# Second attention of a two-layer attention and feed-forward kernel: where VectorE's side work stands between the maxima, when the feed-forward runs, and how the softmax sums are inverted

**Profiler page.** One profiled execution on the slowest core, in us unless ns is written; L12 is line 12 of the kernel. 1 busy time (PEld: TensorE's weight loads), 2 busy tenths in 40 slices (PEclk: granted clock), 3 DMA queues, 4 the chain that ended last, 5 costly groups with the idle time before them and its releaser, 6 DMA issues.

```text
span 853.6 us, 11688 instructions
## 1 busy us (share of the span) xinstructions
PE 561.3 (66%) x4241; PEld 328.8 (39%) x4241; DVE 494.2 (58%) x1047; ACT 330.1 (39%) x490; POOL 226.8 (27%) x276
## 2 busy tenths in 40 slices
PE   3697809657846676703256686797669866797457
PEld 1475707556625555602032232252233422352124
DVE  2357752857613777422766967856888567751242
ACT  1112135654202555500024454446445474346323
POOL 2003133753670000245232044040222200040013
PEclk9898959888857998855558878797889998696659
DMA  8932090142225877322524034202240021002100
GB/s 248 293 102 84 31 304 21 35 103 74 87 104 113 186 195 156 106 68 52 109 49 82 8 97 111 47 2 65 53 112 7 25 41 40 1 2 65 33 6 25
DMA packets 95764, 71.34 MB, mean 84 GB/s; under 512 B 41738, under 2 KB 91036, under 8 KB 94556
## 3 DMA queue, kind: packets, MB, share of 16 engines
q1 hardware_dynamic: 90155, 58.80, 28.3%
q0 software_dynamic: 3504, 11.54, 4.2%
q10 hardware_dynamic: 2048, 0.27, 0.2%
HBM read 34.67 MB, written 27.26 MB: 73 GB/s over the span
## 4 chain that ended last, share of the span: by engine, by line
PE 36%; DVE 21%; issue 15%; POOL 11%; DMA 9%; ACT 5%; SPq 2%; ACTq 1%; DVEq 0%; POOLq 0%
PE ps L973 34%; DVE M L1673 4%; POOL sorted_scratch L741 4%; POOL RW L759 3%; DMA pv_scratch<-wqkvo 2%; DVE RS L1692 2%; DMA q_scratch<-RS 2%; DMA RS<-pv_scratch 2%; DVE acc L1647 1%; PE ps L985 1%; DVE stats L1301 1%; DVE mags L1387 1%; DVE RS L1314 1%; DVE RS L1566 1%; POOL RS L795 1%
## 5 line engine op out<-in xcount | busy, mean ns | idle before, releaser
L1673 DVE TENSOR_REDUCE M<-ps 128x2 f32<-128x512 f32 x256 | 163.7, 683 | 56.4 <-PE ps L973 55.9
L911 ACT ACTIVATE RW<-ps 128x1024 f32<-128x1024 f32 x128 | 128.2, 1025 | 148.2 <-PE ps L973 142.7
L973 PE MATMUL ps<-RS 128*128 128x128 f16 (+3 forms) x912 | 94.0, 266 | 45.5 <-DMA RS<-sorted_scratch 17.4
L973 PEld LDWEIGHTS ps<-RS 128*128 128x128 f16 (+1 forms) x912 | 81.6, 128 | 58.1 <-DVE RS L1571 18.5
L973 PE MATMUL ps<-RW,Vs 128*32 128x256 f32 x1024 | 89.3, 479 | 17.2 <-ACT wqkvo L922 9.0
L973 PE MATMUL ps<-RS,RW 48*128 48x256 bf16 (+1 forms) x448 | 57.2, 309 | 21.6 <-DVE M L1673 20.6
L664 POOL TENSOR_SCALAR var<-mv 128x4 f32<-128x4 f32 x16 | 4.0, 248 | 243.9 <-DVE mv L1306 236.6
L973 PE MATMUL ps<-tmp,xrow 48*128 48x256 bf16 x256 | 31.2, 327 | 53.8 <-DVE M L1673 40.3
L795 POOL TENSOR_TENSOR RS<-RS,RW 128x512 f16<-128x512 f32 x32 | 36.8, 1154 | 71.4 <-ACT RW L958 71.4
L759 POOL DMA_INDIRECT RW<-expert_scratch,pos x32 | 30.8, 963 | 91.5 <-DVE acc L1647 54.5
L973 PE MATMUL ps<-RW,RS 50*128 50x512 bf16 (+1 forms) x224 | 46.2, 424 | 11.0 <-DMA RW<-mlo 7.8
(11 more groups left out here) (215 smaller groups left out, 1009.8 us busy)
## 6 DMA issues: line engine op xcount, KB each, us to landing
sorted_scratch<-zero SPq DMA_DIRECT2D x1, 6144.0 KB, 19.9
expert_scratch<-RS SPq DMA_DIRECT2D x24, 256.0 KB, 2.8
RS<-pv_scratch SPq DMA_DIRECT2D x32, 128.0 KB
q_scratch<-RS SPq DMA_DIRECT2D x16, 192.0 KB, 4.5
RW<-in_wg SPq DMA_DIRECT2D x6, 384.0 KB, 6.1
RW<-in_wu SPq DMA_DIRECT2D x6, 384.0 KB, 6.4
RW<-in_w SPq DMA_DIRECT2D x3, 768.0 KB, 7.5
acc<-in_x SPq DMA_DIRECT2D x4, 512.0 KB, 8.1
```

The lines of the kernel that those rows point to most:

```text
L911: act.activation(PT[:, k, :, :].rearrange("p i k -> p (i k)"), tile("st", n, 2), ACT.Exp, scale=float(HD) ** -0.5)\
L973: return pe.matmul(out, lhsT, rhs, start=first, stop=last)
L1673: dve.tensor_reduce(M[:, 2 * p + kv // 2, at:at + 2], tile("smax", 2 * n + i).rearrange("p (a b) -> p a b", a=2), AX.X, ALU.max).then_inc( ...
```

**Old kernel.**

| | before |
|---|---|
| median of 3 runs | 854.26 us (853.74 to 854.5) |
| the profiled execution | 855.41 us, of which the span from first to last instruction is 853.6 us |
| TensorE busy | 561.3 us, 66% of the span |
| VectorE busy | 494.2 us, 58% |
| ScalarE busy | 330.1 us, 39%; the 128 exponentials of L911 are 128.2 us of it, 1025 ns each |
| GpSimd busy | 226.8 us, 27% |
| chain that ended last, by engine | PE 36%, DVE 21%, issue 15%, POOL 11%, DMA 9%, ACT 5% |

**Reference program.**

```python
def _L1_xattn_ref(query, key_value, Wq, bq, Wk, bk, Wv, bv, Wo, bo):
    # query, key_value: 16 batches x 128 channels x 256 positions
    q = einsum('oc,bct->bot', Wq, query) + bq[None, :, None]
    ...
    q = q * cos + _rotate_half(q) * sin      # 16 heads of 8 channels
    k = k * cos + _rotate_half(k) * sin      # 4 heads, each used by 4 query heads
    scores = einsum('bhqd,bhkd->bhqk', q, k) * scale
    attn = softmax(scores, axis=-1)
    out = einsum('bhqk,bhkd->bhqd', attn, v)
    return einsum('oc,bct->bot', Wo, out) + bo[None, :, None]

x = x + _L0_xattn_ref(_layernorm(x), mask, ctx, ctx, ...)
x = x + _L0_ffn_ref(_layernorm(x), ...)                    # 16 experts, two per row, and two shared ones
x = x + _L1_xattn_ref(_layernorm(x), ctx, ...)
x = x + _L1_ffn_ref(_layernorm(x), W_up, W_gate, W_down)   # silu(up) * gate, weights of three values
```

**Change tried.** The tables `attention` and `scores_at` are written anew, and some steps of work are done in another way. What each part does:

1. **Entry.** The fetches of group 1 no longer follow those of group 0: they come after the queries of group 0 are split. `combine` is one batch a piece, `rows2` one pair of batches a piece, with a semaphore for each half of the fetches. The queries of group 0 are copied from qsplit into QS by six DMAs on chip, without DRAM.
2. **Side work in pieces.** In a group the next group's `combine` stands one batch behind each `max` of step o = 1; the queries' VectorE part (now `q1r`) one batch a piece in steps 3 to 5; from the second group on GpSimd normalises xn3.
3. **Feed-forward one step on.** No `st` stands in steps 15, 16, 23 and 24, where feed-forward of groups 0 and 1 stands. The product of one `ffn` stands one piece behind its matmuls (`prod`). In the first group the scores never pause. Feed-forward of group 2 stands behind the last step, ahead of the last group's `nd` and `o1`.
4. **Sums.** SP copies the sums alone from U into a tile inv of 128 partitions x 64 columns; VectorE inverts that (`inv`), SP stores it in DRAM and reads it back repeated over the 8 rows as den. The numerators go from U to num on chip. The product num x den is GpSimd's. Rows of wo1 are loaded in another order to fit.

```diff
+def pauses(s):
+    g, o = divmod(s, SPG)
+    return o == SPG - 1 and 1 <= g <= NG - 2 or o == 0 and 2 <= g <= NG - 1
+
+def scores():
+    at, t = [], 0
+    for s in range(STEPS + 2):
+        room = 0 if pauses(s) else STEPS if s > STEPS else min(2, max(0, s - 2 - t))
+        at.append(list(range(t, min(t + room, STEPS))))
+        t += len(at[-1])
+    return at
...
-    among[LAST_ROUTED + 2] = [("combine", 0)]
-    among[LAST_ROUTED + 3] = [("rows2", 0)]
+    among[LAST_ROUTED + 1] = [("gather", 0)]
...
-    return p + [("q1", j) for j in range(GB)]
+    p += [("combine", 0), ("combine", 1), ("combine", 2), ("combine", 3), ("rows2", 0), ("q1", 0), ("q1", 1), ("q1r", 0), ("rows2", 1),
+          ("q1r", 1), ("q1", 2), ("q1", 3), ("q1r", 2), ("q1r", 3), ("gather", 1)]
+    return p
...
+        if o == 1:
+            for n in range(GB):
+                side[n] += [("combine", t + n)]
+            side[2] += [("rows2", t // 2)]
...
+    p += [("pv", 2 * STEPS - 2), ("pv", 2 * STEPS - 1), ("take", STEPS - 1), ("xt4", g - 1), ("ffn", e), ("ffn", e + 1), ("prod", e),
+          ("ffn", e + 2), ("prod", e + 1), ("o1", 2 * g), ("o1s", 2 * g), ("inv", 2 * g + 1)]
...
         @block.sync
...
+                if g == 0:
+
+                    for r, term in enumerate((0, 1, 2, 0, 1, 0)):
+                        at = 64 * i + HD * r
+                        sp.dma_start(QS[0][at:at + HD, p, :, :].rearrange("r h k -> r (h k)"), qsplit[:, j, term, :])\
+                            .then_inc(q_stacked[j], 16)
+                else:
+                    sp.dma_start(qd[n].rearrange("t p k -> p t k"), qsplit[:, j, :, :]).then_inc(q_stored[i], 16)
+                    if i:
+                        stacked_queries(n - 1)
+                        stacked_queries(n)
...
                 for q in range(KV):
-                    sp.dma_start(ud[t // KV, :, :, q, :, :].rearrange("i r h k -> r i (h k)"),
-                                 U[p][32 * q:32 * q + HD + 1, :, :, :].rearrange("r i h k -> r i (h k)")).then_inc(u_stored[p], 16)
-                sp.wait_ge(u_stored[p], 16 * KV * (g + 1))
+                    sp.dma_start(inv[32 * q:32 * q + 32, p, :], U[p][32 * q + HD:32 * q + HD + 1, :, :, :].rearrange("r h i k -> r (h i k)"))\
+                        .then_inc(sums_in[p], 16)
...
+                for q in range(KV):
+                    sp.dma_start(num[32 * q:32 * q + 32, 2 * p:2 * p + 2, :].rearrange("r i k -> r (i k)"),
+                                 U[p][32 * q:32 * q + HD, :, :, :].rearrange("r h i k -> r (h i k)")).then_inc(nd_in[p], 16)
+
+            def inverses(n):
+                g, p = divmod(n, PAIRS_C)
+                sp.wait_ge(den_inv, n + 1)
+                sp.dma_start(ud[n].rearrange("q h i (c k) -> (q h i c) k", k=64), inv[:, p, :]).then_inc(inv_stored, 16)
+                sp.wait_ge(inv_stored, 16 * (n + 1))
+                if g:
+                    sp.wait_ge(normed, 2 * (n - 2) + 2)
+                for q in range(KV):
+                    sp.dma_start(den[32 * q:32 * q + 32, 2 * p:2 * p + 2, :].rearrange("r i k -> r (i k)"),
+                                 ud[n, q].rearrange("(o h) i k -> o h (i k)", o=1).broadcast_to([HD, KV, 2 * T])).then_inc(nd_in[p], 16)
...
         @block.gpsimd
...
+            def rows2(n):
...
+                if n >= 2:
+                    pool.wait_ge(ln_rstd[0], NG + n + 1)
+                    normalise_pair(pool, n)
+
+            def nd(n):
+                g, p = divmod(n, 2)
+                pool.wait_ge(nd_in[p], 32 * KV * (g + 1))
+                for j in (2 * p, 2 * p + 1):
+                    pool.tensor_tensor(num[:, j, :], num[:, j, :], den[:, j, :], ALU.mult).then_inc(normed, 1)
...
         @block.scalar
...
-                        act.wait_ge(u_stored[p], 16 * KV * g)
+                        act.wait_ge(nd_in[p], 32 * KV * g)
+                        act.wait_ge(sums_in[p], 16 * KV * g)
...
         @block.vector
...
-            def nd(n):
-                g, p = divmod(n, 2)
-                dve.wait_ge(nd_in[p], 64 * (g + 1))
-                for i in range(2):
-                    j = 2 * p + i
-                    dve.reciprocal(den[:, j, :], den[:, j, :]).then_inc(den_inv, 1)
-                    dve.wait_ge(den_inv, 2 * n + i + 1)
-                    dve.tensor_tensor(num[:, j, :], num[:, j, :], den[:, j, :], ALU.mult).then_inc(normed, 1)
+            def inverses(n):
+                g, p = divmod(n, PAIRS_C)
+                dve.wait_ge(sums_in[p], 16 * KV * (g + 1))
+                dve.reciprocal(inv[:, p, :], inv[:, p, :]).then_inc(den_inv, 1)
```

More of the change, by code:

```diff
@@ L149, in attention @@
+def attention():
+    p, flushed, last = [], set(), -1
+    for s, steps in enumerate(scores()):
+        going, side = s < STEPS, around(s)
+        tiles = [(t, k) for t in steps for k in range(4)]
+        each = len(tiles) // 4
         for n in range(4):
@@ L153, in attention @@
                 p += [("max", KV * s + n)]
-            for t, k in steps[each * n:each * n + each]:
-                if t % SPG != 3 and t and k % 2 == 0:
+            for t, k in tiles[each * n:each * n + each]:
+                behind = t > 0 and t - 1 not in flushed
+                if behind and k % 2 == 0:
                     p += [("pv", 2 * (t - 1) + k // 2)]
                 p += [("st", 4 * t + k)]
-                if t % SPG != 3 and t and k == 2:
+                if behind and k == 2:
@@ L159, in attention @@
                     p += [("take", t - 1)]
[L160 to L168 removed]
+                last = t
@@ L169, in attention @@
+            if pauses(s) and n < 2 and last not in flushed:
+                p += [("pv", 2 * last + n)]
+                if n:
+                    p += [("take", last)]
+                    flushed.add(last)
+            p += side[n]
             if n == 2 and s % 2 == 0 and 0 < s <= STEPS:
                 p += [("stack", s // 2 - 1)]
-        if going and g + 1 < NG:
-            if o == 0:
-                p += [("combine", g + 1)]
-            if o == 1:
-                p += [("rows2", g + 1)]
-            if o == 2:
-                p += [("keys", g + 1)] + [("q1", GB * (g + 1) + j) for j in (0, 1)]
-            if o == 3:
-                p += [("q1", GB * (g + 1) + j) for j in (2, 3)]
@@ L194, in attention @@
+    p += [("prod", e + 2 * EB - 1), ("down4", g), ("down4s", g)]
     return p
@@ L635, in down4 @@
                 sp.dma_start(a["out"][GB * g:GB * g + GB].rearrange("b s d -> s b d"), acc[:, GB * g:GB * g + GB, :]).then_inc(stored, 16)
-            does = dict(at=at, kv1=kv1, down=down, evict=evict, keys=keys, q1=q1, take=take, down4=down4)
+            does = dict(at=at, kv1=kv1, down=down, evict=evict, keys=keys, q1r=q1, take=take, inv=inverses, down4s=down4)
             for what, *n in PIECES:
```

196 lines of the change are left out of this document (115 added, 81 removed).

**Estimate beforehand.** TensorE bounds the feed-forward pairs; VectorE is busiest (75.8%) in the other 26 steps. Entry -17.0, loop -41.2 and end -7.5 sum to -65.7: span 853.6 to 787.9, median 788.6 us; own range 768 to 812, wider 760 to 822.

**Outcome.** Faster: a run takes 4.5% less time than it did.

The changed kernel takes 817.18 us (median; 812.33 to 824.98) against 854.0 (852.69 to 854.5): a ratio of 0.955, 95% interval 0.951 to 0.960. That is 37 us off, where 65.7 were forecast.

A forecast was written before the change was run, and what follows sets the result against it.

The forecast's parts named there:

- (b): Rival, at o1: the inverse's round trip is late and TensorE stands, 3 us at six places, 807 us; chance 0.10.
- Entry, -17.0: Entry into the second attention: first maxima matmul at 391.8 us for 408.85, so -17.0 us, ends -18.4 and -15.6.
- The 28 steps, 247 us: Steps without feed-forward: VectorE's 187 us of work over 0.758 gives 247 us, bounds 212 and 283.
- the share of before: In the steps without feed-forward: VectorE's busy share, 75.8% before the change, was kept because two forces oppose.
- the part on new waits: Waits of VectorE, SP, GpSimd and ScalarE on new transfers and products: all priced at nothing, covered by a step or more.
- The pauses, 60: The two feed-forward pauses in the loop: same matmuls plus a short reciprocal, 29.3 + 0.7 = 30 us each, 60.
- The end, 88.4: From the last maximum to the program's end: 88.4 us for 95.95, so -7.5 us.
- one of the prediction's own signs of being wrong: In the loop: the prediction would be wrong if TensorE waits at o1.
- (d): Rival, slower: stacked maxima land late in each second step, 4.6 us in each of 14 pairs, 868 us; chance 0.04.
- (a): Rival, in the steps: TensorE runs at 1.2 GHz, 28 steps take 277 us for 247, 834 us; chance 0.10.
- the signs: Steps outside the pauses: near 8.8 us each, VectorE busy three quarters, TensorE's clock grant above 0.75.
- (c): Rival, in the steps: the hand-offs close, VectorE's share rises to 90%, 208 us, 750 us in all; chance 0.08.

The follow-up runs named there:

- the tax: Two unread 128x256 reciprocals behind each inverse: 823.99 us on the changed kernel; 809.94 us on the kernel with maxima's DMAs, inverse and fetches moved (788.35 us without).
- fetch_late: Changed kernel with GpSimd's fetches of group 3 behind the last norm's deviation of group 0, not ahead of it: 815.28 us, ratio 0.953.
- inv_first: Changed kernel with the second inverse of a group ahead of the next query copies on SP, not behind them: 803.18 us, ratio 0.938.
- gather1_early: Changed kernel with group 1's fetches ahead of the third and fourth query splits at the entry, not behind them: 821.38 us, ratio 0.959.

**Why the prediction was right and where it failed.**

The sign held, and the time lies in the range of 760 to 822; the value does not lie in the forecast's own range of 768 to 812. The wider range holds it because it was drawn to take in (b), late products at `o1`, and that is one of the things that came. By its steps:

**Entry, -17.0: measured -14.7.** GpSimd's idle follows the first eight fetches as said (7.07 us), the first projection starts at 374.07 for 389.12, and that is all of it. The sum had the copies at 0.35 us an issue and 3.3 us of landing; they take 0.65 and 3.8. Against the forecast, the route on chip is worth nothing: from the first DMA of the second batch to the first maxima it is 386.06 to 394.15 us on chip, 384.76 to 392.91 through DRAM. The Trainium skill says that copies within SBUF do not pay for small pieces (DMA: Bandwidth & Descriptors, Why small descriptors are slow (HBM only)). No run here has small pieces from DRAM to compare; the estimate from that page's figures was 2.9 us of landing, the trace has 3.8, and no advantage over pieces of 8192 bytes that came from DRAM.

**The 28 steps, 247 us: measured 272.1. This is the step that failed.** VectorE's work was sized well (191.7 for 187; an inverse of 64 columns takes 0.54 us for 0.44); at the sum's share it gives 252.9 us, and 19.2 remain. The short pieces did what was said of them: TensorE's longest wait for maxima fell from 6.8 to 3.6 us. Dividing VectorE's work by the share of before was the mistake: a share holds only if every wait shrinks with VectorE's work. The waits that took over hang on other queues, and the part on new waits priced them at nothing. It asked who is queued behind the inverse on SP; what hurt stood ahead of it, the query copies with a wait of their own. It named the fetch behind `nd` on GpSimd, but not the deviation behind the fetch. The fetches of group 1 cost what was said: VectorE waits 1.6 us for them, once. The runs put 18.7 us on the two waits that are new or longer (15.4 for the inverse's way, 3.3 for the fetch ahead of the norm), or 14.1 if of the first only steps 14 and 22 are counted. That is about what remains; the account is not exact, since TensorE stood 4.0 us for products before, too. The stacked maxima are hardly a part of the miss: they cost 14.2 us before and 14.5 after, so the share of before held them already. Without all three waits the 28 steps take 244.3 us. That the forecast's 247 is then met is partly luck: taking away the waits for the stacked maxima gave 13.6 us that the sum had not counted on, VectorE's share is 78.5% there, and the tax shows that its time is worth less than the 1/0.758 that the sum took.

**The pauses, 60: measured 64.7.** TensorE is busy 28.89 of 32.46 us in the first. With the wait for the norm ahead of it gone (`fetch_late`), the first takes 31.0 us, as step 15 then runs at 1.00; what makes up the last 1 us in each was not tested.

**The end, 88.4: measured 84.6.** The last pv ends 21.2 us after the last maximum (22.7 forecast). Feed-forward 2 follows at 2.4 GHz; the chain at its end, start us, us, what:

```profile
755.45 7.08 PE ps L1069 x32
...
773.30 6.40 PE ps L1069 x53
```

It is through at 779.70, 48.1 us from the last maximum for 52.5. TensorE's longest holes behind the last maximum are 3.9 us for the norm and 3.6 for the stacked maxima; between the last score and feed-forward 2, where the prediction had none above 3, the longest is 1.7.

**Rivals.** (b) was the mechanism that came: the inverse late at `o1`, one of the prediction's own signs of being wrong. It was put at 3 us in six places; it is 8.8 us in two, and by the experiment about 11 us with what hangs behind it. (d) had the right place and the wrong size: 14.5 us of waits for stacked maxima in the steps, as before. Shorter steps did not lengthen them, but removing them is worth 13.6 us, which the forecast's share had taken as given. (a) did not come: the mean grant of the 28 steps, weighted by their length, is 0.80, above the 0.75 of the signs. Their mean length is 9.7 us for 8.8. (c) did not come, in no kernel of the study. The forecast counted (b) as a case beside its own; here a part of it came with it.

**What to carry to other kernels.**

VectorE's (or any engine's) time saved in an alternating loop is worth its price only where no wait on another queue ends later: a reciprocal was worth about a fifth of its length with such waits and about three quarters without. So before a share of busy time is divided out, follow each new round trip through its queue, both what stands ahead of its store and what stands behind its consumer, and place the issue that nobody needs soon behind the one that somebody waits for. A small late transfer can cost more than itself, since it is late again on the next engine (product, fetch, deviation, norm), and slower matmuls may follow the wait.

**What the runs showed of the hardware.**

- A copy on chip of 512-byte pieces (16 x 8 of them) takes 0.61 us to issue on SP, and six of them land 3.8 us after the last; three reads of 8192-byte rows from DRAM take 0.30 to 0.34 us each to issue and land 4.3 us after. With the copies on two queues, half the issues each, the last landed 4.7 us after its issue, and 0.4 us was won.
- A normalisation of 128x256 that takes VectorE 0.41 us takes GpSimd 1.28 us (12 of them, 15.2 us); the prediction had bounded it by 0.95. It stands in GpSimd's idle time. A GpSimd product takes 0.72 us (median; 0.90 at worst).

```profile
L533 POOL TENSOR_SCALAR RS<-acc,mv,rstd 128x256 f32<-128x256 f32 x12 | 15.2, 1275 | 0.6
L864 POOL TENSOR_TENSOR RS<-RS 128x256 f32<-128x256 f32 x16 | 11.6, 746 | 84.2 <-DMA RS<-inv_scratch 84.2
```

- VectorE's sums (two SBUF inputs) can stretch beside GpSimd's products. In step 9 of the changed kernel, start us, us, first GpSimd, then VectorE, where two such sums otherwise take 1.00:

```profile
483.01 1.59 POOL L864 TENSOR_TENSOR RS<-RS 128x256 f32<-128x256 f32 x2
```

```profile
482.99 1.90 DVE L1741 SCALAR_TENSOR_TENSOR acc<-RW,topw,acc 128x256 f32<-128x256 f32 x2
```

  One sum takes 1.03 us at worst, 0.48 at most before. The 24 sums take 13.9 us in the whole loop for 11.5 (24 x 0.480), so this is worth 2.4 us of VectorE's time, not the 7 or 16 weighed in the prediction; 1.8 of it in four sums beside products, the rest in three beside GpSimd's normalisations (0.66 for 0.48). The Trainium skill (SBUF — State Buffer, Who interferes with whom) says that a VectorE instruction with two SBUF inputs contends with a GpSimd one that reads SBUF; these rows agree in kind.
- A store of 32 KB landed in 1.6 us with nothing ahead of it on SP's queue for over 10 us (step 16), in 2.9 us behind two query stores (step 14 of `inv_first`), and in 5.3 us behind six reads of 768 KB in all (step 14 of the changed kernel).
- The same step with the same work differs with the clock: step 7 took 9.88 and 10.01 us in the two profiles of the changed kernel, at a grant of 0.65 and 0.66 with TensorE busy 6.93 and 7.02 us, and 6.70 us at 1.00, busy 4.36, in `gather1_early`, whose only edit stands at the entry. The step's wait for stacked maxima is longer at the low grant too (2.1 and 2.0 us for 1.0); which of the two comes first is not shown.
